# Path stage of a graph kernel: part of the message additions moved from VectorE to TensorE

**Trace summary.** One profiled execution on the slowest core, in us unless ns is written; L12 is line 12 of the kernel. 1 busy time (PEld: TensorE's weight loads), 2 busy tenths in 40 slices (PEclk: granted clock), 3 DMA queues, 4 the chain that ended last, 5 costly groups with the idle time before them and its releaser, 6 DMA issues.

```text
span 854.3 us, 14350 instructions
## 1 busy us (share of the span) xinstructions
PE 604.5 (71%) x2240; PEld 385.3 (45%) x2240; DVE 721.8 (84%) x1740; ACT 436.9 (51%) x976; POOL 369.5 (43%) x373
## 2 busy tenths in 40 slices
PE   0000650732705488999989999996799999999996
PEld 0000430622504366777767777774456543333332
DVE  4499999999994268999999999998577669899987
ACT  0500360441603456777766777775578625555555
POOL 3787777785402222222222232221455372455440
PEclk9999995875956889999999999999899989999998
DMA  7850681871712557676766666673798769999995
GB/s 265 291 163 10 178 282 34 262 231 21 229 62 75 191 206 237 238 246 244 249 233 234 245 242 242 244 244 135 231 278 275 248 205 305 306 315 308 312 312 202
DMA packets 96827, 188.64 MB, mean 221 GB/s; under 512 B 18042, under 2 KB 18248, under 8 KB 96398
## 3 DMA queue, kind: packets, MB, share of 16 engines
q1 hardware_dynamic: 59662, 112.15, 38.1%
q0 software_dynamic: 25856, 55.58, 22.5%
q10 hardware_dynamic: 11264, 20.49, 6.3%
HBM read 129.16 MB, written 83.78 MB: 249 GB/s over the span
## 4 chain that ended last, share of the span: by engine, by line
DVE 30%; issue 22%; DMA 13%; PE 13%; DVEq 12%; ACT 7%; POOL 1%; ACTq 1%; SPq 0%; POOLq 0%
DVE stat L995 10%; DVEq L962 6%; DVE arena L962 5%; DVE acc L1053 4%; ACT sq L792 4%; DMA ring<-sum,node_row 4%; DMA ring<-z_d,cols_i 3%; DVEq L970 3%; DMA ring<-in_x 3%; PE p_tab L621 3%; DVE arena L970 2%; DVE arena L1120 2%; PE p_z L551 2%; DMA sum<-ring 2%; PE p_t L551 2%
## 5 line engine op out<-in xcount | busy, mean ns | idle before, releaser
L436 POOL DMA_INDIRECT ring<-sum,node_row x79 | 81.7, 1034 | 216.6 <-DMA ring<-in_x 196.2
L962 DVE SCALAR_TENSOR_TENSOR arena<-arena 128x320 f32 x256 | 140.4, 549 | 19.0 <-DMA arena<-in_x,cols_i 14.8
L970 DVE TENSOR_TENSOR arena<-arena 128x320 f32 x256 | 124.6, 487 | 2.6 <-DVE arena L970 1.5
L603 PE MATMUL p_z<-W_lo,x_hi 128*128 128x512 f32 (+1 forms) x316 | 123.8, 392 | 0.0
L602 PE MATMUL p_z<-W_hi,x_hi 128*128 128x512 f32 (+1 forms) x316 | 123.7, 391 | 0.0
L436 POOL DMA_INDIRECT arena<-sum,node_row x79 | 78.8, 997 | 87.0 <-DVE arena L1120 61.6
L788 ACT ACTIVATE stdv<-mv,epsc 128x1 f32<-128x1 f32 (+1 forms) x158 | 46.5, 294 | 124.3 <-DVE mv L999 124.2
L599 PE MATMUL p_z<-W_hi,x_lo 128*128 128x512 f32 (+1 forms) x316 | 92.7, 416 | 19.4 <-DVE x_lo L1018 16.5
L551 PE MATMUL p_t<-arena,same 128*128 128x256 f32 x80 | 24.6, 437 | 115.3 <-ACT arena L707 87.6
L599 PEld LDWEIGHTS p_z<-W_hi,x_lo 128*128 128x128 f32 (+1 forms) x316 | 53.5, 189 | 41.9 <-issue 34.7
L551 PEld LDWEIGHTS p_t<-arena,same 128*128 128x128 f32 x80 | 16.9, 217 | 119.5 <-issue 88.7
(11 more groups left out here) (176 smaller groups left out, 1350.5 us busy)
## 6 DMA issues: line engine op xcount, KB each, us to landing
ring<-in_x SPq DMA_DIRECT2D x78, 256.0 KB, 2.7
x_d<-ring SPq DMA_DIRECT2D x78, 256.0 KB, 2.5
z_d<-arena SPq DMA_DIRECT2D x78, 256.0 KB, 2.0
ring<-x_d SPq DMA_DIRECT2D x78, 256.0 KB, 4.8
sum<-ring SPq DMA_DIRECT2D x60, 256.0 KB, 4.1
out<-xT ACTq DMA_DIRECT2D x26, 256.0 KB, 4.8
out<-WT ACTq DMA_DIRECT2D x26, 256.0 KB, 4.7
out<-acc ACTq DMA_DIRECT2D x26, 256.0 KB, 4.5
```

Source lines behind the costliest of these rows:

```text
L436: pool.indirect_dma_start(dest, None, table, bass.IndirectOffsetOnAxis(index[0:rows, at:at + 1], 0), **bounds).then_inc(done, 16)
L603: mm = pe.matmul(p_z[k][0:rows, :], x1_hi[:, k, c, 0:rows], W_lo[:, c, :], start=False, stop=(c == KD - 1))
L962: dve.scalar_tensor_tensor(prod[n % 4].rearrange("p (t s) -> p t s", s=EXT)[:, 0:size, :], part(x_src[k], src, size), coef[:, n:n + 1], pa ...
L970: dve.tensor_tensor(to, to, prod[n % 4].rearrange("p (t s) -> p t s", s=EXT)[:, 0:size, :], ALU.add).then_inc(S["path_step"], 1)
```

**Old kernel.**

| what | value |
|---|---|
| median of 3 runs | 856.46 us |
| profiled execution, its span | 856.11 us, 854.3 us |
| VectorE, TensorE busy in the span | 721.8 us, 604.5 us |
| VectorE busy from 90 to 148 us | 56.56 of 58 us |
| TensorE busy from 90 to 148 us | 23.73 us, granted clock 0.80 |
| TensorE busy, clock from 148 to 207 us | 23.20 of 59 us, 0.70 |
| products (L962), additions (L970) | 256 of 549 ns, 256 of 487 ns |
| ScalarE's copy of a 128x512 bank (L746) | 603 ns |
| ScalarE for five tile matrices (L714, L718, L721) | 1.57 + 0.74 + 0.21 us |

**Task.**

```python
x1 = x_nodes[src].reshape(-1, 16, 32)
x2 = x_edges.reshape(-1, 16, 32)
i1, i2, i3 = path_indices[:, 0], path_indices[:, 1], path_indices[:, 2]
contrib = path_coeffs[None, :, None] * x1[:, i1, :] * x2[:, i2, :]
edge_out = zeros((5000, 16, 32)).at[:, i3, :].add(contrib)
out = zeros((10000, 512)).at[dst].add(edge_out.reshape(-1, 512))
...
x = _layernorm(x + out)
x = _layernorm(x + batch_norm(relu(where(indeg > 0, agg, x) @ W.T + b)))
```

**Modification.** Tiles 6 to 9 of each group are summed in PSUM: for every path TensorE multiplies their part of the product by the identity and adds it at a register offset to four joined banks (`p_big`), whose layout is segment by tile by element. The banks are opened and closed for each group by products with a zero operand, and ScalarE copies them to the message buffer. VectorE adds tiles 0 to 5 only. The ring of products has six places instead of four. TensorE sums a tile of the group before after every sixth path. W is turned ahead of the first group, in other banks.

```diff
+        RING = 6
+        PT = 4
+        VT = GT - PT
...
-        p_sum = [bank("p_sum0"), bank("p_sum1")]
-        p_misc = bank("p_misc")
-        p_tab = bank("p_tab")
+        p_big = es.enter_context(nc.psum_tensor("p_big", [P, 4 * D], F32))
+        p_sum = [p_big[:, 0:D], p_big[:, D:2 * D]]
+        p_misc = p_big[:, 2 * D:3 * D]
+        p_tab = p_big[:, 3 * D:4 * D]
...
-                pool.memset(msg[g % 2][:, 0:SIZES[g] * D], 0.0).then_inc(S["group_zeroed"], 1)
+                pool.memset(msg[g % 2][:, 0:VT * D], 0.0).then_inc(S["group_zeroed"], 1)
...
+            def tile_sum(t):
+                at = (t - t // GT * GT) * D
+                if t % GT >= VT:
+                    pe.wait_ge(S["big_out"], PT * (t // GT) + t % GT - VT + 1)
+                sum_tile(t, t, [msg[t // GT % 2][:, at + h * H:at + h * H + H] for h in range(2)], t // 4)
+
+            def open_or_close(first):
+                for b in range(4):
+                    mm = pe.matmul(p_big[:, b * D:(b + 1) * D], zero_l, zero_r, start=first, stop=not first)
+                return mm
...
             for g in range(NG):
-                for t in range(STARTS[g], ENDS[g]):
-                    at = (t - STARTS[g]) * D
-                    sum_tile(t, t, [msg[g % 2][:, at + h * H:at + h * H + H] for h in range(2)], t // 4)
+                if g:
+                    pe.wait_ge(S["big_out"], PT * g)
+                open_or_close(True)
+                for n in range(NPATH):
+                    if n % 2 == 0:
+                        word[0] = pe.snap(words[n // 2], min_val=0, max_val=EXT * SEGS ** 6 - 1)
+                    to = pe.snap((word[0] >> (4 * (3 * (n % 2) + 2) - 2)) & ((SEGS - 1) * PT * EXT), min_val=0,
+                                 max_val=(SEGS - 1) * PT * EXT)
+                    pe.wait_ge(S["path_step"], 2 * NPATH * g + max(2 * n, 1))
+                    pe.matmul(p_big[:, bass.ds(to, PT * EXT)], ident[:], prod[(NPATH * g + n) % RING][:, VT * EXT:GT * EXT],
+                              start=False, stop=False).then_inc(S["added"], 1)
+                    if g and n % 6 == 5:
+                        if n == 5:
+                            pe.wait_ge(S["w_kept"], KD)
+                        tile_sum((g - 1) * GT + n // 6)
+                open_or_close(False).then_inc(S["big_closed"], 1)
+            for t in range(STARTS[-1], ET):
+                tile_sum(t)
...
+                act.wait_ge(S["big_closed"], g + 1)
+                for c in range(PT):
+                    act.copy(msg[g % 2][:, (VT + c) * D:(VT + c + 1) * D].rearrange("p (r s) -> p r s", s=EXT),
+                             p_big[:].rearrange("p (r t s) -> p r t s", t=PT, s=EXT)[:, :, c, :]).then_inc(S["big_out"], 1)
                 act.wait_ge(S["path_done"], ENDS[g])
...
                 def product(n):
+                    if n % 2 == 0 and NPATH * g + n >= RING:
+                        dve.wait_ge(S["added"], NPATH * g + n - RING + 2)
...
-                    to = part(msg[k], to_seg[n], size)
+                    to = part(msg[k], to_seg[n], VT)
```

More of the change, by code:

```diff
@@ L103, in build @@
         msg_tiles = arena[:, 4 * GW:6 * GW]
+        RING = 6
+        PT = 4
+        VT = GT - PT
         w_at = 6 * GW + 16
         prod_at = w_at + KD * D
-        prod = [arena[:, prod_at + k * GT * EXT:prod_at + (k + 1) * GT * EXT] for k in range(4)]
-        coef_at = prod_at + 4 * GT * EXT
+        prod = [arena[:, prod_at + k * GT * EXT:prod_at + (k + 1) * GT * EXT] for k in range(RING)]
+        coef_at = prod_at + RING * GT * EXT
         coef = arena[:, coef_at:coef_at + NPATH]
@@ L119, in build @@
         dst_b = arena[:, dst_at:dst_at + QB]
-        apart = arena[:, dst_at + QB + 1:dst_at + QB + 1 + BATCH * P]
-        assert dst_at + QB + 1 + BATCH * P <= NT * D
+        assert dst_at + QB <= NT * D
+        w_kept = arena[:, w_at:w_at + KD * D].rearrange("p (k q) -> p k q", k=KD)
         wload = arena[:, w_at:w_at + KD * D].rearrange("p (c i) -> p c i", c=KD)
@@ L142, in build @@
         assert 4 * KD * D + 4 * KD * P <= 2 * ET * P
+        apart = xT[:].rearrange("p k c q -> p (k c q)")[:, 0:BATCH * P]
         ident = sb("ident", [P, P], F32)
@@ L198, in build @@
         p_out = p_t + p_z + p_sum
-        p_w = [p_misc, p_tab] + p_sum
+        p_w = p_t + p_z
         gamma_c, beta_c = (p_sum[0][:, k * KD:(k + 1) * KD] for k in (2, 3))
@@ L213, in build @@
             "carry0", "rank_step", "row_numbers", "rows_ready", "cols_psum", "same16_step", "same16_ready",
-            "acc_zeroed", "negb_ready", "rows_v", "table_sent", "reloaded", "table_float", "away_ready", "table_clear", "summed", "first_edges", "edges_again",
+            "acc_zeroed", "negb_ready", "rows_v", "table_sent", "reloaded", "table_float", "away_ready", "table_clear", "w_kept", "added", "big_closed", "big_out", "summed", "first_edges", "edges_again",
         )}
@@ L562, in sum_tile @@
                 same_products(t, j, 0, rows)
-            for g in range(NG):
[L565 to L571, removed]
-                for t in range(STARTS[g], ENDS[g]):
-                    at = (t - STARTS[g]) * D
-                    sum_tile(t, t, [msg[g % 2][:, at + h * H:at + h * H + H] for h in range(2)], t // 4)
+            def tile_sum(t):
[3 more added lines that the diff above has]
+                sum_tile(t, t, [msg[t // GT % 2][:, at + h * H:at + h * H + H] for h in range(2)], t // 4)
@@ new lines, in _ @@
+            zero_l = ident0[0:1, 0:P // 2].bitcast(BF16)
+            zero_r = ident0[0:1, 0:P].bitcast(BF16).unsqueeze(1).broadcast_to([1, 2, 2 * P])
+            def open_or_close(first):
+                for b in range(4):
+                    mm = pe.matmul(p_big[:, b * D:(b + 1) * D], zero_l, zero_r, start=first, stop=not first)
+                return mm
+            pe.wait_ge(S["w_loaded"], 16)
+            pe.wait_ge(S["cols_ready"], 4)
+            for k in range(KD):
+                for c in range(KD):
+                    mm = pe.transpose(p_w[k][:, c * P:(c + 1) * P], wload[:, c, k * P:(k + 1) * P], ident[:])
+                mm.then_inc(S["wt_psum"], 1)
@@ new lines, in _ @@
+            pe.wait_ge(S["path_ready"], 1)
+            words = [pe.alloc_register(f"peword{w}") for w in range(NPATH // 2)]
+            pe.load(words, path_w)
+            word = {}
+            for g in range(NG):
+                if g:
[14 more added lines that the diff above has]
+                open_or_close(False).then_inc(S["big_closed"], 1)
@@ L575, in _ @@
+            for t in range(STARTS[-1], ET):
+                tile_sum(t)
             pe.wait_ge(S["table_float"], 1)
-            pe.wait_ge(S["W_lo_ready"], KD)
             pe.transpose(p_tab[:, 0:NT], tab_rows, ident[0:NT, 0:NT]).then_inc(S["table_sum"], 1)
@@ L742, in _ @@
                 same_matrix(STARTS[g], STARTS[g], 0)
-                if g == 1:
+                if g == 0:
                     for k in range(KD):
@@ L746, in _ @@
                         act.copy(W_hi[:, k, :], p_w[k][:]).then_inc(S["wt_ready"], 1)
+                    for k in range(KD):
+                        act.copy(w_kept[:, k, :], p_w[k][:]).then_inc(S["w_kept"], 1)
+                act.wait_ge(S["big_closed"], g + 1)
+                for c in range(PT):
+                    act.copy(msg[g % 2][:, (VT + c) * D:(VT + c + 1) * D].rearrange("p (r s) -> p r s", s=EXT),
+                             p_big[:].rearrange("p (r t s) -> p r t s", t=PT, s=EXT)[:, :, c, :]).then_inc(S["big_out"], 1)
                 act.wait_ge(S["path_done"], ENDS[g])
@@ L855, in link @@
                 dve.wait_ge(S[name], count[name])
-            dve.memset(msg[0][:, 0:SIZES[0] * D], 0.0).then_inc(S["first_group_zeroed"], 1)
+            dve.memset(msg[0][:, 0:VT * D], 0.0).then_inc(S["first_group_zeroed"], 1)
             dve.wait_ge(S["first_rows"], 16 * 6)
@@ L962, in product @@
                     dve.scalar_tensor_tensor(
-                        prod[n % 4].rearrange("p (t s) -> p t s", s=EXT)[:, 0:size, :], part(x_src[k], src, size),
+                        prod[(NPATH * g + n) % RING].rearrange("p (t s) -> p t s", s=EXT)[:, 0:size, :], part(x_src[k], src, size),
                         coef[:, n:n + 1], part(x_edge[k], edge, size), ALU.mult, ALU.mult).then_inc(S["path_step"], 1)
                 def add(n):
-                    to = part(msg[k], to_seg[n], size)
+                    to = part(msg[k], to_seg[n], VT)
                     dve.wait_ge(S["path_step"], GROUP_STEPS * g + (2 * n + 1))
-                    dve.tensor_tensor(to, to, prod[n % 4].rearrange("p (t s) -> p t s", s=EXT)[:, 0:size, :], ALU.add
+                    dve.tensor_tensor(to, to, prod[(NPATH * g + n) % RING].rearrange("p (t s) -> p t s", s=EXT)[:, 0:VT, :], ALU.add
                                       ).then_inc(S["path_step"], 1)
@@ L985, in _ @@
             dve.wait_ge(S["same_saved"], 16)
-            dve.wait_ge(S["wt_ready"], KD)
+            dve.wait_ge(S["w_kept"], KD)
```

(2 more changed lines are left out.)

**Estimate beforehand.** VectorE was taken to bound the path stage: 34 us saved, less 11.5 at group boundaries and 4 at the end, gives 18.5, taken as 16 for register work. Forecast 840 us, between 828 and 856.

**After the run.** The kernel now needs 0.83% more time.

The changed kernel takes 861.81 us (median of 20 runs, 856.01 to 865.66), the kernel before 854.91 us in the same series (20 runs, 851.30 to 865.95): a ratio of 1.0083, 95% interval 1.0062 to 1.0104. It is slower by 0.8%, where 840 us, 2% faster, was forecast. The profiled execution took 864.25 us (span 862.4 us); before, 856.11 us (854.3 us).

A forecast was written before the change was run, and what follows sets the result against it.

The forecast's parts named there:

- What bounds the stage: Path stage: VectorE sets the pace, products and additions without a gap, one path every 0.86 us, the addition 0.40 us.
- The size of the saving: Path stage: 128 of 320 elements fewer make each of 256 additions about 0.13 us shorter, 34 us, all on the path.
- the forecast's own number: Path stage after the change: a VectorE path of 0.73 us, six of them 4.4 us.
- The allowance for register work: Path stage: a little less overlap of register work lowers the net saving from 18.5 to 16 us.
- What comes back at the group ends: Three group boundaries: later zeroing, bank closing, matrices, copies and reopening cost 1.5 us once and 5 us twice, 11.5 us.
- At the end of the stage: After the last path: the last group's copies stand ahead of its tile sums, costing 4 us.
- TensorE keep up while its clock stays high: Path stage: products of about 0.3 us; six and one tile sum take 3.5 us against 4.4 us of VectorE paths.
- The strongest way to a slower kernel: Path stage: TensorE at half clock or awaiting register addresses, three groups lose 19 us each, about 900 us; chance of slower 0.14.

**Why the prediction was wrong.**

**What bounds the stage: right, but one layer short.** It was said that VectorE sets the pace and that its two instructions follow each other without a gap. They did, but VectorE's sequencer, which works out the segment offsets in registers, needed as long for a path as the two instructions, and the shorter addition laid it bare. The views of the two lines in the kernel before, in which DVEq is VectorE's sequencer and the times are minimum, median and maximum in ns, show its work for the products (L962) and for the additions (L970):

```profile
L962 DVEq ALU_OP  x640: 40/40/57, 32.2 to 263.4; - x160
L962 DVEq FUSED_REGOPS  x512: 57/77/115, 32.3 to 263.4; - x171
...
L970 DVEq ALU_OP  x512: 45/45/50, 33.6 to 264.6; - x171
L970 DVEq FUSED_REGOPS  x256: 57/57/57, 33.8 to 264.7; - x128
```

That is 2.5 instructions of 40 ns and two of 77 ns a path for the product, 0.25 us, and two of 45 and one of 57 ns for the addition, 0.15 us. The page of before named the sequencer too: its chain that ended last gives DVEq 12%, 6% of it on the line of the products. The same chain from 60 to 64 us, in the first group, by line:

```profile
by line: issue 36.4%; DVEq L962 23.8%; DVE arena L962 21.4%; DVEq L970 12.8%; DVE arena L970 5.8%; DVEq L960 1.8%
```

The kernel makes each addition wait for the addition before it, and the sequencer begins an addition's register instructions only when that wait is over, 0.04 us after the end of the earlier one. From there to the start of the next product it takes 0.74 us, before the change and after it. So a chain of four pieces runs through every two paths of the kernel before: from a product to the addition 0.46 us, the addition 0.48, the 0.04 and the 0.74, in all the 1.72 us that two paths take there.

**The size of the saving: the step that failed.** The addition was to become 0.13 us shorter and the stage 256 x 0.13 = 34 us. The addition became 0.135 us shorter (487 to 352 ns), but a path only 0.06 us, 15 us in all. A duration is not a distance between starts: of the distance from addition to product (0.40 us) only about 0.07 us went, and then the sequencer set it, at 0.30 and 0.36 us in turn. The chain says the same: with the shorter addition it is 0.47 + 0.35 + 0.04 + 0.74 = 1.60 us, as measured, and an addition stands in it once in two paths, so that half of what it loses reaches a path. With six tiles added by VectorE and the other four left out, with no part of TensorE, the paths took the same 0.82 us and the kernel 841.21 us. With two tiles added by VectorE and eight left out the addition fell to 0.22 us and the distance stayed at 0.31; there the sequencer waits for no addition any more and needs 0.78 us a path for its own instructions. With constant offsets in the changed kernel the distance fell to 0.27 us and a path to 0.73, the forecast's own number. The allowance for register work in the forecast was 2.5 us, and 19 were needed. No run took away only the wait of an addition for the one before, or only the register addresses, so what each of them adds to the register instructions stays open.

The Trainium skill, "VectorE: DVE Perf Modes", section on the TRN2 errata, gives an fp32 addition of N elements as (N + 151) cycles at 0.96 GHz; an estimate by it is 491, 357 and 224 ns for 320, 192 and 64 elements. The traces agree, with 487, 352 and 219 ns. "Perfetto Trace Analysis", section "Sequencer Loop", of the Trainium skill has the sequencer read one instruction after the other, push engine instructions into a queue and execute control instructions itself. The constant offsets agree with that: with the register instructions gone, the distance is 0.27 us in place of 0.30 to 0.36.

**What comes back at the group ends: right in its sum.** The forecast was 11.5 us for three group ends, by the chain from the last tile sum over GpSimd's zeroing, and by closing the banks, ScalarE's matrices, copies and reopening. Measured: 8.2 us of waits inside the groups and 4.0 us of later starts, 12.2 us; the first end cost 3.0 us where 1.5 were forecast, the others 4.7 and 4.5 where 5 were. At the end of the stage 4 us were forecast, for copies that stand ahead of the last tile sums, and 4.5 measured. With the matrices formed during the first group, 1.8 of these 4.5 us came back, the node stage started 5.4 us sooner and the kernel took 855.59 us.

**TensorE: right away from the group ends.** About 0.3 us was forecast for a product: the trace has six that stood in the ring in 1.54 us. Away from the group ends VectorE waited for TensorE once, for 0.7 us, and in the first group, in which the granted clock was 0.50 (1.2 GHz), not at all. The forecast let TensorE keep up while its clock stays high, and at the group ends it was low: at each of the three reopenings the granted clock was 0.50, opening the banks took 1.88 us where closing them at the end of the stage took 1.03, and the next six products took 2.93 us. VectorE's three waits after a group's sixth path, 2.0 to 2.3 us each, hold some of that; no run tells how much.

**The strongest way to a slower kernel, TensorE as the limit, did not come.** The kernel became slower by another way, the smaller saving against the forecast costs.

**The main cause.** The register work of VectorE's sequencer caps what a shorter addition can give: 15.4 us in place of 34. The handover to TensorE (banks closed, copied and reopened, messages zeroed later) costs 12.2 us at the group ends and 4.5 at the end of the stage. With 0.2 us at its start the path stage ends 1.5 us later than before (2.5 us in a second pair of traces) and not 18.5 us sooner. Without the handover, with the same additions on VectorE, the kernel takes 841.21 us, 20 us less than the changed one. Of the measured difference, 6.9 us in the first series and 4.2 us in a second one (861.20 against 857.04 us), the rest is not in the path stage. In the first trace it lies in the node stage, 291.3 against 284.7 us with row gathers landing after 3.6 in place of 3.3 us; in a second trace of the same program that stage took 284.9 us. So the longer node stage comes and goes with the same program. That the transfers cause it is only suggested by their landing times, and whether the change has a part in how often it comes stays open.

**What to carry to other kernels.**

Before an instruction is shortened, count what its engine's sequencer does between it and the next one: offsets from registers cost there, and a row of the sequencer's own instructions or its share of the chain (DVEq) tells how far the distance between starts can fall. Look also for what the sequencer waits for before that work: here the end of the addition before, which let half of the shorter addition through to a path. Price a change by the distance, not by the instruction's duration. And look at the engine that feeds the stage: GpSimd needed 42.6 us (149.2 to 191.8) of a 58 us group for loads and zeroing and 13.1 us more for its table rows (191.9 to 205.1), so even a much faster VectorE would soon have waited for it. With constant offsets, at 0.73 us a path, it did, for 19.4 us.

**What was not expected.**

GpSimd's gather issues were slower in the kernels in which VectorE's instructions follow more closely. The groups of GpSimd's instructions from 80 to 215 us, the fetches of node segments for the later groups, in the kernel before:

```profile
L436 POOL DMA_INDIRECT arena<-in_x,cols_i x20 | 19.5, 977 | 7.8 <-issue 5.5 <-DVEq L981 2.3
```

and with two tiles added:

```profile
L436 POOL DMA_INDIRECT arena<-in_x,cols_i x20 | 23.6, 1181 | 6.1 <-issue 6.1
```

They went from 0.98 to 1.18 us each, with a path of 0.88 and of 0.79 us. The closeness alone does not order the runs: with constant offsets, at 0.73 us a path, they took 1.12 us. With two tiles added GpSimd, which then waited for no other engine, needed 62.3 us from one zeroing to the next (139.1 to 201.4), while VectorE's group shrank to 50. The Trainium skill, "GPSIMD Engine Reference", section "Specifications", says that GpSimd shares its SBUF interfaces with VectorE and meets contention from VectorE instructions with two SBUF inputs, as both instructions of a path are. That the issues are slower in all the runs with shorter paths agrees with it, but no run here separates it from other causes.
